# The recurrence's preparation with k and q left unscaled, and a reordered front, in a two-layer decoder kernel

## The chip, the cores and the metric

One Trainium2 chip, one core of it. The engines are TensorE (PE), VectorE (DVE), ScalarE (ACT), GpSimd (POOL) and SyncE (SP), whose queue issues the DMAs. The metric is the device time of one execution in microseconds: before the change 811.32 us, the median of three runs (810.12 to 814.31).

## The reference

A decoder of two layers over x of shape (16, 128, 128): 16 sequences (B) of 128 tokens (S) and 128 features (D), 16 heads of 8. The change lies in the first attention (a convolved, gated delta rule) and reaches into the code of the recurrence after it, which the kernel runs beside it. Cut to what matters:

```python
hidden = layernorm(x)
p20 = rmsnorm(p20_scan(hidden, decay_log, theta), vnorm_scale)   # complex scan: rotate, scan, rotate back
p20_q, p20_k, p20_v = split(p20 @ p20c_W)
q_in, k_in, v_in, dec_in, beta_in, gate_in = split(hidden @ ctrl_W + ctrl_b)
q_in, k_in, v_in = silu(causal_conv4(...))                       # four taps each
queries, keys, values = q_in + ramp * p20_q, k_in + ramp * p20_k, v_in + ramp * p20_v
g, beta = log_sigmoid(dec_in), sigmoid(beta_in)
q, k = l2norm(q), l2norm(k)          # x * rsqrt(sum(x*x) + 1e-6)
for t in range(128):
    state = state * exp(g_t)
    v_err = (v_t - state @ k_t) * beta_t
    state = state + outer(k_t, v_err)
    o_t = state @ q_t * 8 ** -0.5
normed_reads = rmsnorm(o, mnorm_scale)
x = x + sigmoid(gate_in) * (concat(normed_reads, p20) @ out_W + out_b)
```

## The kernel before

The program is a row of blocks; in each, every engine has its own instruction list, in written order, and semaphores join them. Nothing is planned at run time: the order of the source is the order on the engine.

The first block (`attn0_front`) works feature-major, in four chunks of 512 columns (4 sequences of 128 tokens). It normalises x, turns it (`xnT`), and makes three products with `ctrl_W` (k, q, v) that ScalarE copies with a bias into padded tiles (`f_pad`, L418). GpSimd builds tables of cosine and sine (`cosT`, `sinT`) by doubling, 1, 2, 4 ... 64 columns wide (L307 to L318), and then the diagonal matrices `f_diag` with which TensorE convolves v (L350). VectorE convolves k and q with four taps each (`conv`, L473 and L475, 2048 elements a row). Around the scan VectorE multiplies with the tables: L485 to L489 per chunk, then, after TensorE has swapped each pair of features (`swapped_z`, L355), the "y" products L494 to L496. ScalarE squares y, TensorE sums it over the features (L361), ScalarE takes the root, VectorE the reciprocal (L507), TensorE spreads it over the partitions (L379), VectorE makes `npT` (L511). The tail (decay and beta of every head, L367, L500) and the output gate (L374, L504) stand on VectorE between the q convolution and the reciprocal. Last come twelve products with `p20c_W` (L391) and their sums with the convolved k, v, q (L522); each of the three is stored to DRAM and loaded again head-major (`heads_k`, `heads_v`, `heads_q`): partition = (sequence, pair of heads), the rest head, feature, token.

The second block (`recurrences`) first prepares on VectorE: sums of squares of k (`fold`, L949 to L955), `hist[..., 8]` = v times beta (L960), the reciprocal root of the sums (L963), k scaled (L965), its copy `kt` with the token outermost (in the profile `oT`, L966), and `kbt` = k times minus decay times beta (L967, `r_kbt`). Then follow 128 steps, each with a multiplication, a reduction, an outer product and an addition per half of the heads (L1019, L1024, L1027, L1033), and on ScalarE the decayed state (L865). Other work is hung into given steps `t` of this loop on every engine: q's squares and fold (t = 0 and 6), its scaling into `qt` (t = 10 and 12), copies of turned x (`xT`) and of turned weights, the scans of the context, and, 6 to 50 steps behind each chunk of 16 tokens, the read of the states with q, its rms norm, the output product, and the second recurrence. The reads are GpSimd's (`read`, L707 to L715, half a chunk at a time; the last chunk is VectorE's), as is the power -0.5 (L734). The first read waits for q, for the constants loaded late (`later`) and for the rates made of them (L697).

## Time and profile before

| | |
|---|---|
| median of three runs | 811.32 us |
| profiled execution | 816.37 us, of which the span 814.4 us |
| VectorE busy | 600.1 us, 74% of the span |
| TensorE / ScalarE / GpSimd busy | 72% / 50% / 32% |
| first block | to about 92 us |
| preparation of the recurrence, from k's landing | 98.07 to 118.03 us |
| loop of 128 steps | from 118 us on |

Busy shares say how much of the span an engine was executing. They don't say what ends the program: for that, the idle times inside a stretch count, with the name behind the arrow that tells what ended them. The profiled execution ran 5 us longer than the median, so differences are taken within it and then carried over.

### The profile page before, as it was taken

Reading aid. Unit: us, or ns where it says so; the run is one execution under the profiler, and the core shown is the slowest. Engines: PE = TensorE matmul, PEld = TensorE weight load, DVE = VectorE, ACT = ScalarE, POOL = GpSimd, SP = SyncE. Lnnn points to the kernel's source line nnn. Section 1 sums busy time; section 2 is a strip of 40 time slices with the busy share of each in tenths; the row PEclk is TensorE's granted clock in tenths of the full one; section 3 lists DMA queues with packets and bytes.
Section 4 is the critical chain, followed back from the end, with each engine's and each line's share of the span. In section 5 each row is a group of like instructions: output and inputs, shape, how many; then the busy total and the mean of one; then the engine's idle time right before and its main releaser. Section 6 shows DMA issues by size and latency. Waiting matters only on the chain. (4 is left out here: it accounts for less than half of the span.)

```text
span 814.4 us, 15454 instructions
## 1 busy us (share of the span) xinstructions
PE 588.1 (72%) x5442; PEld 343.6 (42%) x5442; DVE 600.1 (74%) x2037; ACT 406.1 (50%) x855; POOL 262.0 (32%) x347
## 2 busy tenths in 40 slices
PE   2698510457888788897245799988999985999264
PEld 1246310335665566566113366664433331556112
DVE  6588589998899989762877468848288884453887
ACT  3515125445454545222164557646488872776154
POOL 6900001666675655210000200001299991002000
PEclk9989955669899989998558779989699995999655
DMA  3000762000000000000100000000000000000001
GB/s 77 0 1 0 233 182 56 0 15 14 14 1 15 14 14 2 14 14 0 53 0 0 1 4 4 4 4 1 0 1 1 1 0 1 2 2 2 1 0 52
DMA packets 36687, 16.28 MB, mean 20 GB/s; under 512 B 21570, under 2 KB 34434, under 8 KB 36226
## 3 DMA queue, kind: packets, MB, share of 16 engines
q1 hardware_dynamic: 36610, 15.29, 7.5%
q8 instruction: 43, 0.70, 0.3%
q14 instruction: 34, 0.28, 0.1%
HBM read 10.05 MB, written 5.24 MB: 19 GB/s over the span
## 5 line engine op out<-in xcount | busy, mean ns | idle before, releaser
L540 PE MATMUL ps<-bandmask,identb 128*128 128x256 bf16 (+1 forms) x864 | 144.7, 304 | 4.6 <-DVE r_minus_A L1048 4.6
L865 ACT ACTIVATE r_decayed<-r_hist,gb 128x64 f32<-128x64 f32 x256 | 75.2, 340 | 72.1 <-DVE r_hist L1033 70.2
L540 PEld LDWEIGHTS ps<-bandmask,identb 128*128 128x128 bf16 x864 | 87.3, 114 | 50.4 <-issue 33.5
L765 PE MATMUL ps<-ctrl_W,WT 128*128 128x16 f32 x254 | 48.6, 267 | 30.2 <-DVE ctrl_W L1042 28.3
L765 PEld LDWEIGHTS ps<-ctrl_W,WT 128*128 128x128 f32 x254 | 43.5, 203 | 60.9 <-DVE ctrl_W L1042 54.6
L899 ACT ACTIVATE ctrl_W<-ps 128x16 f32<-128x16 f32 x128 | 23.4, 183 | 73.0 <-PE ps L765 58.0
L2029 DVE TENSOR_REDUCE tops<-ps 128x8 f32<-128x1024 f32 x32 | 39.2, 1225 | 18.2 <-PE ps L1915 18.2
L2008 POOL TENSOR_TENSOR t_halves<-t_e 128x512 f32<-128x512 f32 x32 | 40.8, 1276 | 30.4 <-ACT t_e L1979 29.9
L1033 DVE TENSOR_TENSOR r_hist<-r_decayed,ps 128x64 f32<-128x64 f32 x256 | 46.1, 215 | 5.2 <-ACT r_decayed L865 3.5
L1019 DVE TENSOR_TENSOR r_prod<-r_hist,ps 128x72 f32<-128x72 f32 x256 | 46.3, 222 | 0.4
L1024 DVE TENSOR_REDUCE ps<-r_prod 128x8 f32<-128x72 f32 x256 | 46.5, 227 | 0.0
L707 POOL TENSOR_TENSOR r_hist<-r_hist,r_qt 128x512 f32<-128x512 f32 x28 | 34.1, 1240 | 36.9 <-DVE r_hist L1033 24.6
L1027 DVE TENSOR_TENSOR ps<-ps,oT 128x64 f32<-128x64 f32 x256 | 46.0, 225 | 0.0
L1042 DVE TENSOR_TENSOR ctrl_W<-ctrl_W,r_gate 128x16 f32<-128x16 f32 x127 | 26.8, 211 | 23.0 <-ACT ctrl_W L899 22.3
L1775 ACT ACTIVATE de<-ps 128x1024 f32<-128x1024 f32 x32 | 32.6, 1021 | 22.3 <-PE ps L1723 22.3
L734 POOL TENSOR_TENSOR r_inverse<-r_ms,r_half 128x32 f32<-128x32 f32 x8 | 43.5, 5432 | 0.7
L2011 POOL TENSOR_TENSOR t_halves<-xn 128x512 f32<-128x512 f32 x32 | 40.7, 1270 | 5.4 <-ACT xn L1988 4.3
L2033 DVE TENSOR_REDUCE t_zz<-t_halves 128x16 f32<-128x1024 f32 x32 | 38.6, 1209 | 2.1 <-POOL t_halves L2011 2.1
L1915 PE MATMUL ps<-k,qT 32*128 32x512 f32 x128 | 38.0, 671 | 1.4 <-DVE minus_one L2024 1.4
L1933 PE MATMUL ps<-minus_one,topT 32*128 32x512 f32 x128 | 37.1, 656 | 0.4 <-ACT topT L1983 0.4
L1650 DVE TENSOR_REDUCE btop_t<-ps 128x8 f32<-128x512 f32 x32 | 22.0, 688 | 20.4 <-PE ps L1534 20.4
L1979 ACT ACTIVATE t_e<-ps 128x1024 f32<-128x1024 f32 x32 | 32.8, 1025 | 7.4 <-PE ps L1933 5.1
(419 smaller groups left out, 1391.2 us busy)
## 6 DMA issues: line engine op xcount, KB each, us to landing
qkv_dram<-f_qkv SPq DMA_DIRECT2D x3, 1024.0 KB, 6.4
heads_k<-qkv_dram SPq DMA_DIRECT2D x1, 1024.0 KB, 7.9
heads_v<-qkv_dram SPq DMA_DIRECT2D x1, 1024.0 KB, 9.8
heads_q<-qkv_dram SPq DMA_DIRECT2D x1, 1024.0 KB, 5.1
o_dram<-heads_q SPq DMA_DIRECT2D x8, 128.0 KB, 1.7
r_oT<-o_dram SPq DMA_DIRECT2D x8, 128.0 KB, 2.8
out_dram<-x_res SPq DMA_DIRECT2D x4, 256.0 KB, 2.4
xnT<-in_L_ffn_w_dram SPq DMA_DIRECT2D x2, 256.0 KB, 3.5
```

The costliest lines, as they stand in the source:

```text
L540: nc.tensor.matmul(out, K.identb[:, :], K.bandmask[:, 0:out.shape[-1] // S, :].rearrange("p a k -> p (a k)"), start=start, stop=True, skip ...
L734: g.tensor_tensor(out=inverse[:, :, :], in0=ms[:, :, :], in1=half[:, :, :], op=ALU.pow).then_inc(s["o_inverse"], 1)
L765: nc.tensor.matmul(step_cols(n), K.wt["L0_xattn_A"], gs[:, n % 2, :], start=False, stop=True, skip_group_check=True).then_inc(s["fed"], 1)
L865: nc.scalar.activation(decayed[:, h, :, :], hist[:, t, h, :, 0:HD], ACT.Copy, scale=gam[:, h, t:t + 1]).then_inc(s["decayed"], 1)
L1019: V.tensor_tensor(out=prod[:, h, :, :], in0=hist[:, t, h, :, :], in1=kb_near[:, t % CH, h, :].unsqueeze(1).to_broadcast([P, HD, W]), op=AL ...
L1024: V.tensor_reduce(err[:, h, :], prod[:, h, :, :], AX.X, ALU.add).then_inc(s["step"], 1)
L1027: V.tensor_tensor(out=outer[:, h, :, :], in0=err[:, h, :].unsqueeze(2).to_broadcast([P, HD, HD]), in1=kt[:, t, h, :].unsqueeze(1).to_broad ...
L1033: V.tensor_tensor(out=hist[:, t + 1, h, :, 0:HD], in0=decayed[:, h, :, :], in1=outer[:, h, :, :], op=ALU.add).then_inc(s["step"], 1)
L2008: g.tensor_tensor(out=halves[n % 3][:, 0, :, :], in0=e[u][:, :, 0:S // 2], in1=e[u][:, :, S // 2:], op=ALU.add).then_inc(s["folded"], 1)
L2011: g.tensor_tensor(out=halves[n % 3][:, 1, :, :], in0=e2[u][:, :, 0:S // 2], in1=e2[u][:, :, S // 2:], op=ALU.add).then_inc(s["folded2"], 1)
L2029: V.tensor_reduce(tops(n), scores_of(n).rearrange("p (a h) k -> p a h k", a=2), AX.X, ALU.max).then_inc(s["top"], 1)
L2033: V.tensor_reduce(zz[:, :, (n - 3) * UH:(n - 2) * UH], halves[n % 3][:, :, :, :], AX.X, ALU.add).then_inc(s["sums"], 1)
```

## The change

In the front, GpSimd stops its doubling at 32 columns and VectorE makes the last two doublings and the sign, ahead of the k convolution. The products for tail and gate move up on TensorE, ahead of the v convolution; the tail's addition moves up on VectorE, ahead of the rotation; the gate's addition goes, since ScalarE applies the sigmoid straight from PSUM with the bias. The q convolution is split into its taps, which stand between the y products and around the reciprocal.

In the recurrence k isn't scaled. With r = 1 / (sum of k squares + 1e-6), `kbt` gets k times (minus decay times beta times r), and the value column gets v times beta times the root of r; so the error carries the missing factors and `kt` is k as loaded, turned by ScalarE (in the profile `oT`). VectorE makes both products for the first 32 tokens (`HEAD`), GpSimd for the other 96. q isn't scaled either: the norm after the read cancels the factor, only its epsilon takes q's squares (`q_eps`), and `out_W` takes a factor of the root of 8. The scaling of q and the tile `qt` go, and the reads take q head-major as it was loaded. The copies of x, weights and context move to later steps.

```diff
@@ -303,7 +305,7 @@
   m = 1
-  while m < S:
+  while m < S // 4:
     p.add(g.tensor_scalar(m1[:, 0:m], sinT[:, 0:m], C["sin"], None, ALU.mult))
...
@@ -318,7 +320,7 @@
     m *= 2
-  g.tensor_scalar(sinT[:, :], sinT[:, :], C["sign"], None, ALU.mult).then_inc(s["tables"], 1)
+  assert p.n == 2 + 11 * POOL_DOUBLINGS
...
@@ -342,10 +344,21 @@
       ctrl(i, c)
+  pe.wait_ge(s["ctrl_in"], 3 * NC)
+  for b in range(B):
+    last = nc.tensor.matmul(K.bank[0][:, b * 2 * H:(b + 1) * 2 * H], K.xnT[:, b * S:(b + 1) * S],
+                K.ctrl_W[:, 3 * D:3 * D + 2 * H], start=True, stop=True)
+  last.then_inc(s["tail_mm"], 1)
+  for c in range(NC):
+    if c == NC - 1:
+      pe.wait_ge(s["tail_in"], 1)
+    nc.tensor.matmul(K.bank[(c + 1) % NC][:, :], K.ctrl_W[:, 3 * D + 2 * H:3 * D + TAIL],
+            K.xnT[:, c * CT:(c + 1) * CT], start=True, stop=True).then_inc(s["gate_mm"], 1)
   pe.wait_ge(s["diag"], KCONV)
...
-    pe.wait_ge(s["ctrl_in"], 2 * NC + c + 1)
+    pe.wait_ge(s["gate_sig"], NC if c == 0 else c)
     for k in range(KCONV):
...
@@ -381,7 +382,7 @@
       last.then_inc(s["rs_spread"], 1)
-  pe.wait_ge(s["gate_in"], NC)
+  pe.wait_ge(s["silu_v"], NC)
   for n, i in enumerate(STORE):
...
@@ -420,6 +421,15 @@
   for c in range(NC):
+    act.wait_ge(s["gate_mm"], c + 1)
+    nc.scalar.activation(K.gT[:, :, c * BC:(c + 1) * BC].rearrange("p t b -> p b t"), bank3((c + 1) % NC), ACT.Sigmoid,
+              bias=C["gate_b"]).then_inc(s["gate_sig"], 1)
+  act.wait_ge(s["tail_in"], 1)
+  nc.scalar.activation(gb_tok[:, :, :, :].rearrange("p k b h -> p b k h"), K.tail[:, :, 0:2 * H].rearrange(
+    "p b (k h) -> p b k h", k=2), ACT.Sigmoid).then_inc(s["tail_sig"], 1)
+  act.wait_ge(s["conv"], 4)
+  nc.scalar.activation(qkv[0][:, :, :], qkv[0][:, :, :], ACT.Silu).then_inc(s["silu_in"], 1)
+  for c in range(NC):
     act.wait_ge(s["conv_v"], c + 1)
...
@@ -428,13 +438,8 @@
             bias=K.eps5[:, 1:2]).then_inc(s["ms_std"], 1)
-  for i in range(2):
-    act.wait_ge(s["conv"], 4 * (i + 1))
-    nc.scalar.activation(qkv[i][:, :, :], qkv[i][:, :, :], ACT.Silu).then_inc(s["silu_in"], 1)
-  act.wait_ge(s["gate_in"], NC)
-  nc.scalar.activation(gb_tok[:, :, :, :].rearrange("p k b h -> p b k h"), K.tail[:, :, 0:2 * H].rearrange(
-    "p b (k h) -> p b k h", k=2), ACT.Sigmoid).then_inc(s["tail_sig"], 1)
-  nc.scalar.activation(K.gT[:, :, :], K.gT[:, :, :], ACT.Sigmoid).then_inc(s["gate_sig"], 1)
+  act.wait_ge(s["conv"], 8)
+  nc.scalar.activation(qkv[1][:, :, :], qkv[1][:, :, :], ACT.Silu).then_inc(s["silu_in"], 1)
   act.wait_ge(s["gb_transposed"], 1)
...
@@ -475,9 +480,23 @@
       dve.wait_ge(s["conv"], 4 * i + k + 1)
+  dve.wait_ge(s["loops"], 2 + 11 * POOL_DOUBLINGS)
+  for m in (S // 4, S // 2):
+    v.add(V.tensor_scalar(m1[:, 0:m], sinT[:, 0:m], C["sin"], None, ALU.mult))
+    v.add(V.tensor_scalar(m2[:, 0:m], cosT[:, 0:m], C["sin"], None, ALU.mult))
+    v.add(V.tensor_tensor(out=C["sin2"], in0=C["sin"], in1=C["sin"], op=ALU.mult))
+    v.add(V.tensor_tensor(out=C["angle_k"], in0=C["sin"], in1=C["cos"], op=ALU.mult))
+    v.link(V.tensor_tensor(out=C["cos2"], in0=C["cos"], in1=C["cos"], op=ALU.mult))
+    v.add(V.scalar_tensor_tensor(cosT[:, m:2 * m], cosT[:, 0:m], C["cos"], m1[:, 0:m], ALU.mult, ALU.subtract))
+    v.link(V.scalar_tensor_tensor(sinT[:, m:2 * m], sinT[:, 0:m], C["cos"], m2[:, 0:m], ALU.mult, ALU.add))
+    v.add(V.tensor_tensor(out=C["sin"], in0=C["angle_k"], in1=C["angle_k"], op=ALU.add))
+    v.link(V.tensor_tensor(out=C["cos"], in0=C["cos2"], in1=C["sin2"], op=ALU.subtract))
+  v.link(V.tensor_scalar(sinT[:, :], sinT[:, :], C["sign"], None, ALU.mult))
   conv(0)
-  dve.wait_ge(s["tables"], 1)
+  dve.wait_ge(s["tail_mm"], 1)
+  V.tensor_tensor(out=K.tail[:, :, :], in0=K.bank[0][:, :].rearrange("p (b c) -> p b c", c=2 * H),
+          in1=K.tail_b[:, :].unsqueeze(1).to_broadcast([P, B, 2 * H]), op=ALU.add).then_inc(s["tail_in"], 1)
   for c in range(NC):
...
@@ -490,21 +509,17 @@
   for c in range(NC):
+    if c >= 2:
+      conv(1, (c - 2,))
     dve.wait_ge(s["swapped_z"], c + 1)
...
             op=ALU.subtract).then_inc(s["y_ready"], 1)
-  conv(1)
-  dve.wait_ge(s["tail_mm"], 1)
-  V.tensor_tensor(out=K.tail[:, :, :], in0=K.bank[0][:, :].rearrange("p (b c) -> p b c", c=2 * H),
-          in1=K.tail_b[:, :].unsqueeze(1).to_broadcast([P, B, 2 * H]), op=ALU.add).then_inc(s["tail_in"], 1)
-  for c in range(NC):
-    dve.wait_ge(s["gate_mm"], c + 1)
-    V.tensor_scalar(K.gT[:, :, c * BC:(c + 1) * BC].rearrange("p t b -> p b t"), bank3((c + 1) % NC), C["gate_b"], None,
-            ALU.add).then_inc(s["gate_in"], 1)
+  conv(1, (2,))
   dve.wait_ge(s["ms_std"], 1)
   V.reciprocal(msr[:, 1, :], msr[:, 0, :]).then_inc(s["rs_ready"], 1)
+  conv(1, (3,))
   dve.wait_ge(s["y_ready"], NC)
...
@@ -629,7 +644,7 @@
-return qt[:, c0:c0 + n, h, :].unsqueeze(2).to_broadcast([P, n, HD, HD])
+return q[:, h, :, c0:c0 + n].rearrange("p c t -> p t c").unsqueeze(2).to_broadcast([P, n, HD, HD])
...
@@ -690,13 +705,23 @@
   g.memset(mean_col[:, :], 1.0 / D).then_inc(s["consts"], 1)
+  pool.wait_ge(s["k_scaled"], 7)
+  for h in range(2):
+    g.tensor_tensor(out=kbt[:, HEAD:S, h, 0:HD].rearrange("p t c -> p c t"), in0=k[:, h, :, HEAD:S],
+            in1=gbt[:, h, HEAD:S].unsqueeze(1).to_broadcast([P, HD, S - HEAD]),
+            op=ALU.mult).then_inc(s["k_rest"], 1)
+  for h in range(2):
+    g.tensor_tensor(out=hist[:, HEAD:S, h, :, HD].rearrange("p t c -> p c t"), in0=vv[:, h, :, HEAD:S],
+            in1=rk[:, h, HEAD:S].unsqueeze(1).to_broadcast([P, HD, S - HEAD]),
+            op=ALU.mult).then_inc(s["k_rest"], 1)
   p = Steps(pool, s["rates"])
...
   pool.wait_ge(s["half"], 1)
-  pool.wait_ge(s["q_scaled"], 1)
+  pool.wait_ge(K.loaded[1], 16)
+  pool.wait_ge(s["q_eps"], 1)
...
@@ -727,7 +752,8 @@
       pool.wait_ge(s["read_sums"], c + 1)
-      g.tensor_scalar(ms[:, :, :], ms[:, :, :], 1.0 / HD, 1e-6, ALU.mult, ALU.add).then_inc(s["mean_sq"], 1)
+      g.tensor_tensor(out=ms[:, :, :], in0=ms[:, :, :], in1=q_eps[:, :, c * CH:(c + 1) * CH],
+              op=ALU.add).then_inc(s["mean_sq"], 1)
       pool.wait_ge(s["mean_sq"], c + 1)
...
@@ -851,8 +877,9 @@
   nc.scalar.activation(sq[:, :, :, :], k[:, :, :, :], ACT.Square).then_inc(s["k_sq"], 1)
-  act.wait_ge(s["k_squares"], 1)
-  nc.scalar.activation(rk[:, :, :], rk[:, :, :], ACT.Sqrt, bias=K.eps5[:, 1:2]).then_inc(s["k_std"], 1)
+  nc.scalar.activation(by_head(kt[:, :, :, :]), k[:, :, :, :], ACT.Copy).then_inc(s["k_turned"], 1)
+  act.wait_ge(s["k_inverse"], 1)
+  nc.scalar.activation(rk[:, :, :], rk2[:, :, :], ACT.Sqrt).then_inc(s["k_root"], 1)
   weights = [(K.WT[:, 4 * g:min(4 * g + 4, len(WN)), :].rearrange("p a c -> p (a c)"),
...
@@ -869,22 +896,19 @@
       nc.scalar.activation(sq[:, :, :, :], q[:, :, :, :], ACT.Square).then_inc(s["q_sq"], 1)
-    if t == 8:
-      act.wait_ge(s["q_squares"], 1)
-      nc.scalar.activation(rq[:, :, :], rq[:, :, :], ACT.Sqrt, bias=K.eps5[:, 1:2]).then_inc(s["q_std"], 1)
-    if 1 <= t <= NC:
-      c = t - 1
-      act.wait_ge(s["k_scaled"], 8)
+    if 10 <= t < 10 + NC:
+      c = t - 10
+      act.wait_ge(s["k_rest"], 4)
       act.wait_ge(s["x_turned"], c + 1)
...
                 K.bank[X_BANKS[c]][:, :].rearrange("p (b t) -> p b t", t=S), ACT.Copy).then_inc(s["xT"], 1)
-    if 9 <= t < 9 + len(weights):
+    if 14 <= t < 14 + len(weights):
       act.wait_ge(s["wt_done"], 1)
-      dst, src = weights[t - 9]
+      dst, src = weights[t - 14]
       nc.scalar.activation(dst, src, ACT.Copy).then_inc(s["wt_evac"], 1)
-    if 16 <= t < 16 + NC:
-      c = t - 16
+    if 20 <= t < 20 + NC:
+      c = t - 20
       act.wait_ge(s["q_squares"], 1)
...
@@ -954,17 +978,23 @@
   dve.wait_ge(s["k_sq"], 1)
-  fold(sq, s["k_fold"], rk, s["k_squares"])
+  fold(sq, s["k_fold"], rk2, s["k_squares"])
+  dve.wait_ge(s["k_squares"], 1)
+  V.tensor_scalar(rk2[:, :, :], rk2[:, :, :], 1e-6, None, ALU.add).then_inc(s["k_eps"], 1)
+  dve.wait_ge(s["k_eps"], 1)
+  V.reciprocal(rk2[:, :, :], rk2[:, :, :]).then_inc(s["k_inverse"], 1)
+  dve.wait_ge(s["k_inverse"], 1)
+  pre.link(V.tensor_tensor(out=gbt[:, :, :], in0=gbt[:, :, :], in1=rk2[:, :, :], op=ALU.mult))
+  pre.add(V.tensor_tensor(out=by_head(kbt[:, 0:HEAD, :, 0:HD]), in0=k[:, :, :, 0:HEAD], in1=heads(gbt[:, :, 0:HEAD]),
+              op=ALU.mult))
+  dve.wait_ge(s["k_root"], 1)
   dve.wait_ge(K.loaded[2], 16)
+  pre.link(V.tensor_tensor(out=rk[:, :, :], in0=rk[:, :, :], in1=bet, op=ALU.mult))
   for h in range(2):
-    pre.add(V.tensor_tensor(out=hist[:, 0:S, h, :, HD].rearrange("p t c -> p c t"), in0=vv[:, h, :, :],
-                in1=bet[:, h, :].unsqueeze(1).to_broadcast([P, HD, S]), op=ALU.mult))
-  dve.wait_ge(s["k_std"], 1)
-  V.reciprocal(rk[:, :, :], rk[:, :, :]).then_inc(s["k_inverse"], 1)
-  dve.wait_ge(s["k_inverse"], 1)
-  pre.link(V.tensor_tensor(out=k[:, :, :, :], in0=k[:, :, :, :], in1=heads(rk[:, :, :]), op=ALU.mult))
-  pre.add(V.tensor_copy(by_head(kt[:, :, :, :]), k[:, :, :, :]))
-  pre.link(V.tensor_tensor(out=by_head(kbt[:, :, :, 0:HD]), in0=k[:, :, :, :], in1=heads(gbt[:, :, :]), op=ALU.mult))
+    pre.add(V.tensor_tensor(out=hist[:, 0:HEAD, h, :, HD].rearrange("p t c -> p c t"), in0=vv[:, h, :, 0:HEAD],
+                in1=rk[:, h, 0:HEAD].unsqueeze(1).to_broadcast([P, HD, HEAD]), op=ALU.mult))
+  pre.wait()
+  dve.wait_ge(s["k_turned"], 1)
   assert pre.n == 8
...
@@ -1000,15 +1030,13 @@
       dve.wait_ge(s["q_sq"], 1)
-      fold(sq, s["q_fold"], rq, s["q_squares"])
-    if t == 10:
-      dve.wait_ge(s["q_std"], 1)
-      pre.link(V.reciprocal(rq[:, :, :], rq[:, :, :]))
-      V.tensor_scalar(rq[:, :, :], rq[:, :, :], HD ** -0.5, None, ALU.mult).then_inc(s["q_inverse"], 1)
-    if t == 12:
-      dve.wait_ge(s["q_inverse"], 1)
-      V.tensor_tensor(out=by_head(qt[:, :, :, :]), in0=q[:, :, :, :], in1=heads(rq[:, :, :]),
-              op=ALU.mult).then_inc(s["q_scaled"], 1)
+      fold(sq, s["q_fold"], q_eps, s["q_squares"])
+      dve.wait_ge(s["q_squares"], 1)
+      V.tensor_scalar(q_eps[:, :, :], q_eps[:, :, :], 1e-6 * HD * HD, 1e-12 * HD * HD, ALU.mult,
+              ALU.add).then_inc(s["q_eps"], 1)
+    if t == HEAD:
+      dve.wait_ge(s["k_rest"], 4)
     for h in range(2 if t < S else 0):
...
@@ -1041,18 +1069,20 @@
               in1=gate[:, n // CH % 2, n % CH, :], op=ALU.mult).then_inc(s["gated"], 1)
-    if t == 20:
+    if t == 22:
       dve.wait_ge(s["later"], 16 * len(K.later))
       dve.wait_ge(s["wt_evac"], 6)
-      V.tensor_scalar(K.out_W[:, 0, :], K.out_W[:, 0, :], C["mnorm"], None, ALU.mult).then_inc(s["out_W"], 1)
+      V.tensor_scalar(K.out_W[:, 0, :], K.out_W[:, 0, :], C["mnorm"], HD ** 0.5, ALU.mult,
+              ALU.mult).then_inc(s["out_W"], 1)
       V.tensor_scalar(minus_A[:, :], K.wt["L0_xattn_A"], -1.0, None, ALU.mult).then_inc(s["minus_A"], 1)
-    if 22 <= t < 22 + NC:
-      c = t - 22
+    if 25 <= t < 25 + NC:
+      c = t - 25
       dve.wait_ge(s["rates"], 3)
...
     if t == S:
+      dve.wait_ge(K.loaded[1], 16)
       dve.wait_ge(s["step"], 8 * S)
```

TensorE's list in the first block, before, from the last swap on (`f_diag`: v convolution, `swap`: pairs of features swapped, 128x32: the tail, `ones`: sums over features, `msr`: the spread).

```order
L355 MATMUL ps<-f_v,swap 128x512
L361 MATMUL ps<-ones,f_v 128x128 x16
L367 MATMUL ps<-ctrl_W,xnT 128x32 x16
L374 MATMUL ps<-xnT,ctrl_W 128x512 x4
L379 MATMUL ps<-ident,msr 128x128 x16
L391 MATMUL ps<-npT,p20c_W 128x512 x12
```

And now, from the k and q and v products on:

```order
L335 MATMUL ps<-xnT,ctrl_W 128x512 x8
L349 MATMUL ps<-ctrl_W,xnT 128x32 x16
L356 MATMUL ps<-xnT,ctrl_W 128x512 x4
L363 MATMUL ps<-f_pad,f_diag 128x512 x4
L368 MATMUL ps<-f_v,swap 128x512
```

Tail (L349) and gate (L356) stand ahead of the first v convolution, and the sums are followed straight by the spread.

VectorE's list in the first block, before: from the last y products (L494 to L496) to `npT`.

```order
L494 TENSOR_TENSOR f_v<-ps,sinT 128x512
L495 TENSOR_TENSOR f_v<-f_v,cosT 128x512
L496 TENSOR_TENSOR f_v<-f_v 128x512
L473 TENSOR_SCALAR f_qkv<-f_pad,cols 128x2048
L475 SCALAR_TENSOR_TENSOR f_qkv<-f_pad,cols,f_qkv 128x2048 x3
L500 TENSOR_TENSOR tail<-ps,tail_b 128x512
L504 TENSOR_SCALAR gT<-ps,cols 128x4x128 x4
L507 RECIPROCAL msr<-msr 128x16
L511 SCALAR_TENSOR_TENSOR npT<-ps,cols,f_v 128x512 x4
```

And now, from the first q tap on:

```order
L478 TENSOR_SCALAR f_qkv<-f_pad,cols 128x2048
L515 TENSOR_TENSOR f_v<-ps,sinT 128x512
L516 TENSOR_TENSOR f_v<-f_v,cosT 128x512
L517 TENSOR_TENSOR f_v<-f_v 128x512
L480 SCALAR_TENSOR_TENSOR f_qkv<-f_pad,cols,f_qkv 128x2048
L515 TENSOR_TENSOR f_v<-ps,sinT 128x512
L516 TENSOR_TENSOR f_v<-f_v,cosT 128x512
L517 TENSOR_TENSOR f_v<-f_v 128x512
L480 SCALAR_TENSOR_TENSOR f_qkv<-f_pad,cols,f_qkv 128x2048
L521 RECIPROCAL msr<-msr 128x16
L480 SCALAR_TENSOR_TENSOR f_qkv<-f_pad,cols,f_qkv 128x2048
L526 SCALAR_TENSOR_TENSOR npT<-ps,cols,f_v 128x512 x4
```

Three of the four q taps are ahead of the reciprocal, one behind it; tail and gate are gone from here.

VectorE's list in the second block, before, from the folds of k to the copy with which step 0 begins (`heads_k`, `heads_v`: k and v as loaded; `oT`: `kt`).

```order
L949 TENSOR_TENSOR retained<-retained 128x2x512
L952 TENSOR_TENSOR retained<-retained 128x2x256
L955 TENSOR_TENSOR r_rk<-retained 128x256
L960 TENSOR_TENSOR r_hist<-heads_v,gb 128x8x128 x2
L963 RECIPROCAL r_rk<-r_rk 128x256
L965 TENSOR_TENSOR heads_k<-heads_k,r_rk 128x2048
L966 COPY oT<-heads_k 128x16x128
L967 TENSOR_TENSOR r_kbt<-heads_k,r_gbt 128x2x8x128
L1016 COPY ps<-r_kbt 128x288
```

And now:

```order
L973 TENSOR_TENSOR retained<-retained 128x2x512
L976 TENSOR_TENSOR retained<-retained 128x2x256
L979 TENSOR_TENSOR r_rk<-retained 128x256
L983 TENSOR_SCALAR r_rk<-r_rk 128x256
L985 RECIPROCAL r_rk<-r_rk 128x256
L987 TENSOR_TENSOR r_gbt<-r_gbt,r_rk 128x256
L988 TENSOR_TENSOR r_kbt<-heads_k,r_gbt 128x2x8x32
L992 TENSOR_TENSOR r_rk<-r_rk,gb 128x256
L994 TENSOR_TENSOR r_hist<-heads_v,r_rk 128x8x32 x2
L1044 COPY ps<-r_kbt 128x288
```

The products of 2048 elements are gone or a quarter of their size; five operations of 256 elements a row stand in their place.

## Rows read from the trace of the kernel before

**Rows 1.** Timeline, VectorE, front (start us, duration us, engine, line, operation, shapes, idle, releaser).

```profile
25.98 7.13 DVE L475 SCALAR_TENSOR_TENSOR f_qkv<-f_pad,cols,f_qkv 128x2048 f32<-128x2048 f32 x3
...
37.71 0.80 DVE L485 TENSOR_TENSOR f_v<-xnT,cosT 128x512 f32<-128x512 f32 x1 [4.61 <-POOL sinT L321]
...
50.71 0.69 DVE L494 TENSOR_TENSOR f_v<-ps,sinT 128x512 f32<-128x512 f32 x1
...
62.24 1.28 DVE L473 TENSOR_SCALAR f_qkv<-f_pad,cols 128x2048 f32<-128x2048 f32 x1
...
71.33 3.77 DVE L504 TENSOR_SCALAR gT<-ps,cols 128x512 f32<-128x512 f32 x4
```

**Rows 2.** Timeline, TensorE, front.

```profile
47.11 3.60 PE L350 MATMUL ps<-f_pad,f_diag 128*128 128x512 f32 x8
50.54 1.02 PE L355 MATMUL ps<-f_v,swap 128*128 128x512 f32 x2
...
64.17 3.66 PE L367 MATMUL ps<-ctrl_W,xnT 128*128 128x32 f32 x32
67.66 2.82 PE L374 MATMUL ps<-xnT,ctrl_W 128*128 128x512 f32 x6
...
75.23 5.47 PE L379 MATMUL ps<-ident,msr 128*128 128x128 f32 x32 [2.64 <-DVE msr L507]
80.54 10.46 PE L391 MATMUL ps<-npT,p20c_W 128*128 128x512 f32 x24
```

**Rows 3.** Busy time by window (stretch, length, PE, PEld, DVE, ACT, POOL, clock, DMA).

```profile
140.12:144.44 4.32, 1.39 (x7) 1.42 (x8) 4.32 (x33) 1.99 (x9) 4.02 (x5) 0.50 0.00 2
189.90:216.40 26.50, 22.02 (x148) 15.89 (x149) 24.21 (x148) 13.44 (x52) 17.13 (x20) 0.92 0.07 10
40.00:46.20 6.20, 5.81 (x8) 2.56 (x9) 6.10 (x8) 0.00 (x0) 0.34 (x1) 0.59 0.00 0
```

**Rows 4.** Timeline, ScalarE, front and start of the recurrence.

```profile
34.16 0.69 ACT L418 ACTIVATE f_pad<-ps,cols 128x512 f32<-128x512 f32 x1 [0.17 <-PE ps L333]
...
63.01 1.28 ACT L429 ACT_TABLE_LOAD   x1
...
98.07 1.91 ACT L853 ACTIVATE retained<-heads_k 128x2048 f32<-128x2048 f32 x1 [5.97 <-DMA heads_k<-qkv_dram]
...
122.62 1.02 ACT L880 ACTIVATE heads_k<-ps 128x512 f32<-128x512 f32 x1
```

**Rows 5.** Timeline, VectorE, preparation of the recurrence.

```profile
102.00 0.43 DVE L955 TENSOR_TENSOR r_rk<-retained 128x256 f32<-128x256 f32 x1
104.68 3.62 DVE L960 TENSOR_TENSOR r_hist<-heads_v,gb 128x1024 f32<-128x1024 f32 x2 [2.25 <-DMA heads_v<-qkv_dram]
108.16 1.72 DVE L963 RECIPROCAL r_rk<-r_rk 128x256 f32<-128x256 f32 x1
...
114.02 3.98 DVE L967 TENSOR_TENSOR r_kbt<-heads_k,r_gbt 128x2048 f32<-128x2048 f32 x1
118.03 0.46 DVE L1016 COPY ps<-r_kbt 128x288 f32<-128x288 f32 x1
```

**Rows 6.** Timeline, VectorE, q's scaling in the loop.

```profile
132.53 1.74 DVE L1006 RECIPROCAL r_rq<-r_rq 128x256 f32<-128x256 f32 x1
...
136.69 3.60 DVE L1010 TENSOR_TENSOR r_qt<-heads_q,r_rq 128x2048 f32<-128x2048 f32 x1
```

**Rows 7.** Timeline, GpSimd, tables and first read.

```profile
23.48 0.19 POOL L318 TENSOR_TENSOR cols<-cols 128x1 f32<-128x1 f32 x1
...
36.02 0.32 POOL L315 TENSOR_TENSOR cosT<-cosT,f_m 128x64 f32<-128x64 f32 x1
...
126.39 1.77 POOL L697 TENSOR_SCALAR ctrl_W<-ctrl_W,cols 128x512 f32<-128x512 f32 x1 [32.92 <-DMA clips<-in_L_ffn_clip_down_dram]
...
140.42 2.34 POOL L707 TENSOR_TENSOR r_hist<-r_hist,r_qt 128x512 f32<-128x512 f32 x2 [12.26 <-DVE r_prod L1019]
...
144.95 0.64 POOL L715 TENSOR_TENSOR heads_v<-r_hist 128x64 f32<-128x64 f32 x2
```

31 lines of the change are left out of this document (11 added, 20 removed).

## The prediction

> **What bounds the kernel now.** I read the windows table first, then each engine's timeline. In the recurrence VectorE is busy 24.21 us of a chunk's 26.5 us and GpSimd 17.13 us [rows 3]. The change leaves the steps of that loop alone; what it touches lies ahead of the loop and in its first 23 steps, where VectorE is also what everything waits for. The reader is to see three things. First, VectorE idles before the rotation, which waits 4.61 us for the GpSimd's sine table (idle and releaser stand in brackets) [rows 1]. Second, between the end of the y products (62.2 us) and the spreading matmuls at 75.23 us TensorE and ScalarE wait for VectorE, which runs the q convolution, the tail and the gates [rows 1, 2]. Third, k is in SBUF at 98.07 us, and step 0 begins only with the copy at 118.03 us: 19.96 us of preparation, nearly all on VectorE [rows 5].
>
> **The front, part by part.** I follow the new order with the old durations.
> GpSimd now ends its table work with the 16-wide doubling, whose last row is at 23.48 us [rows 7], so the table is half done at 23.7. VectorE takes the two last doublings and the sign, 19 small instructions. They aren't in the trace on this engine. Above: twice the GpSimd time of the whole last stage, 33.8 to 37.0 us, is 6.4, with the sign 7.0 us. Below: 0.07 us each, 1.4 us. I take 2.8, 0.15 us each, nearer to VectorE's own small rows. The k convolution (1.28 + 7.13 = 8.4 [rows 1]) then ends at 23.7 + 2.8 + 8.4 = 34.9. Even so it doesn't matter much, for the next instruction waits anyway: the tail matmuls follow the twelfth input copy of ScalarE, which ends at 34.16 + 0.69 = 34.85 [rows 4], and take 3.66 [rows 2], so the tail add starts at 38.6. The doublings may cost 6.5 us before they count; at their upper end the tail add comes 0.5 late. Its add costs 0.69, the same shape as a y product [rows 1]: the rotation starts at 39.3, 1.6 later than before (37.71).
> From there VectorE is the chain: rotation and scans 50.71 - 37.71 = 13.0, four y chunks of three 0.69 products with gaps, 2.1 each, 8.4, and ahead of the reciprocal three of the four q taps, 1.28 + 2.38 + 2.38 = 6.0 (a third of the 7.13 is 2.38). 39.3 + 13.0 + 8.4 + 6.0 = 66.7; reciprocal 0.2: 66.9. Before it was 75.2, so 8.3 is gained: the last tap, the tail add and the four gate adds (3.77 [rows 1]) leave the way, and the two idle times shrink, against the 3.6 of new idle before the tail add.
> Is something else late? The gate matmuls take 4 x 0.94 (from 2.82 for three) and end at 42.2 [rows 2]. The four gate sigmoids write transposed, as the 1.02 us copies of this shape do [rows 4], and end at about 43.5; the v convolution then runs 3.60 and a swap 1.0 per chunk [rows 2] in a cadence of 4.3, so the four swaps end at 48.1, 52.4, 56.7, 61.0. VectorE wants them at 52.3, 54.4, 57.7, 62.2. All in time, the last by 1.2. ScalarE ends the last square at 65.0, the sums end at 66.0, the root with its table load at 66.6, a hair before 66.7.
> TensorE: the spread took 80.54 - 75.23 = 5.31 [rows 2], at a low clock at first, after 2.6 us without work; 32 passes of about this kind took 3.66 with the tail. Now it has had the sums just before, so I take 3.9 and the first p20c product at 70.9; VectorE's last q tap ends at 69.4, its first product at 70.2, in time. 80.54 - 70.9 = **9.6 us** earlier; with a slow spread 8.2. ScalarE's q SiLU (69.4 to 71.3) is needed 7 us later. Stores and loads of k, v, q hang on these products and shift with them.
>
> **The preparation.** Counted in the old times, from k at 98.07. Sums of squares end at 102.43 as before [rows 5]. Then epsilon 0.3, reciprocal 1.72: 104.5. Gate x inverse 0.45: 104.95. The kbt product for 32 of 128 tokens is a quarter of 3.98, 1.0: 106.0. Beta x root 0.45: 106.4. Two v products for 32 tokens, a quarter of 3.62: 0.9, with waits 107.4. Gone: the scaling of k, its copy, and three quarters of two products. Three others must be ready. v has landed at 104.68 [rows 5]. ScalarE squares k (to 99.98), turns k into kt, a new operation: below, the 1.91 of a straight pass of this size; above, four times the 1.02 of a 512-wide transposed copy, 4.1; I take 3.6. With the table load of 1.28 [rows 4] and 0.5 for the root that ends at 99.98 + 3.6 + 1.28 + 0.5 = 105.4, in the upper case at 105.9. Needed at 106.0. Hidden either way. Step 0's copy stands at 107.5 instead of 118.03: **10.5 us**. Range 9 to 11.
>
> **The loop's first steps.** A step is 4.32 / 4 = 1.08 us [rows 3]. Gone are the reciprocal and scaling of q at step 10 (1.74 and about 0.3, 2.0) and the product at step 12 (136.69 to 140.12, where the windows row takes up the next step, 3.4) [rows 3, 6]; new is one epsilon operation of 0.3: 2.0 + 3.4 - 0.3 = 5.1 gained. Lost: GpSimd does the other 96 tokens, four products of 768 elements. 512 take 2.34 / 2 = 1.17 [rows 7], so 1.8 each, 7.2 in all, to 114.6. They are due at step 32 and at step 10: hidden. But the fold of q at step 6 starts about 114.5 and may meet the last of them; no row shows what that costs, so 0 to 1.8, a whole product; I take 0.2, as it is over by then.
> The stall I expect is at step 22. GpSimd starts reading only when the last constant has landed, 126.39, and its rates row is 1.77 [rows 7]. Before, step 12 at 140.12 came later; now this is what ends last. A read of half a chunk took from 140.42 to 144.95 + 0.64, 5.2 [rows 7], two of them with a gap: 128.2 to 133.4 to 138.7. Step 22 now begins at 107.9 + 22 x 1.08 + 3.1 (fold) + 1.3 (copies beside) = 136.0; ScalarE's square of the read chunk stands there in order and waits to 138.7, ahead of the decay of step 23, which VectorE wants at about 138.4 and gets at 139.8. 1.3 lost. So 5.1 - 0.2 - 1.3 = **3.6 us** (0 to 5). From there the loop is the old one; the transposes of the context come one step after their banks' last copy instead of two, under 0.3.
>
> **Weighed against the skill.** First, q is now read with 512 bytes between elements where it was packed. The 64-wide sums of the read, whose inputs stand 36 bytes apart, take 0.32 each, the packed 64-wide subtraction of the table 0.32 too [rows 7]: no cost seen, at a small size. The Trainium skill (GPSIMD Engine Reference, 7. Performance pitfalls for Q7 kernels) says that a read with steps over 8 bytes costs half as much again per element. By that rule the first operation of a read takes about 1.8 instead of 1.17. I give it a case below.
> Second, while GpSimd was busy 4.02 of 4.32 us the steps beside it kept their 1.08 [rows 3]. The Trainium skill (SBUF — State Buffer, Who interferes with whom) says that only a VectorE operation with two SBUF inputs or in a two-port mode contends, and then blocks whole. By that the moved 7.2 us are free but for the fold; with the rule's worst case the fold term is 1.8 instead of 0.2.
>
> **Sum.** 9.6 + 10.5 + 3.6 = 23.7 us. The profiled execution took 816.4, its span 814.4; 792.7 and 790.7 then. The median of the runs before is 811.3, 5 below the profiled one; the forecast is **787.6 us**. Own range: front 8 to 9.7, preparation 9 to 11, loop 0 to 5: 785 to 794.
>
> **Rivals.**
> A: strided reads on GpSimd. If each first operation grows by 0.6 us, the two reads ahead of step 22 end 2.4 later and the loop term is 1.2. In the steady loop GpSimd has 9.4 us free per chunk [rows 3], so the 2.4 more per chunk only lengthen collisions: seven chunks at up to 0.4, 2.8. Time 787.6 + 2.4 + 2.8 = 793. For it: the page's rule. Against: the 0.32 rows.
> B: new waits eat half. The clock in the window of the first v convolution was 0.59 [rows 3]; if it falls in the 1.3 us before it now, the first chunk is 2.4 slower, the swaps come late (+1.2), and the spread too stays slow (+1.4). If also kt costs far more than the copies say (+2) and step 22 waits 3 more, the gain is 16: 795. For it: three engines meet within 1.2 us. Against: each has its own reserve.
> C: slower than before. The strided first operation of GpSimd must be so slow that GpSimd becomes the bound of the loop. It runs four times per chunk; the free 9.4 us are used up at +2.35 us each, 3.5 instead of 1.17. From there each more microsecond costs 4 per chunk, 28 in seven. At 4.6 us each the loss is 31 and the time 787.6 + 31 = 818. For it only that the step has grown from packed to 512 bytes; against it, no row shows any factor like four.
> D: the change moves VectorE's work but the start of the recurrence hangs on loads. v lands at 104.68 [rows 5] and is now needed at 106.4, with 1.7 us to spare. If it came 3 later the gain would be 1.3 smaller: 789, in the range.
>
> **Chances.** Forecast 0.68, A 0.14, B and D 0.12, C 0.03, and 0.03 for no change, all terms failing at once. 0.5%, 4 us, is what a measurement of this kernel can tell. Faster by over that: 0.94; within 0.03; slower 0.03. The range for 8 in 10 takes the forecast's own, A, most of B, and 3 us below for waits whose end I have placed too late: 782 to 797.
>
> **What would show it.** Right: the tail add near 38.6 with idle before it released by TensorE; the reciprocal near 67; first p20c product near 71; step 0's copy 9.5 us behind k's landing (20.0 before); only half of GpSimd's time on k beside the first steps; a wait of ScalarE for GpSimd at step 22; 26.5 us per chunk as before; 768-wide products at 1.8. Wrong: L732 well over 1.2 us (A, C); v convolution's first chunk over 5 us, or a k copy over 4.2 (B); a chunk longer than before with no slower GpSimd row would be a cause that I haven't named.

## The result: half of the forecast gain

| | before | after |
|---|---|---|
| median | 810.72 us (4 runs, 809.44 to 814.31) | 798.81 us (4 runs, 795.47 to 801.0) |
| ratio to before, 95% interval | 1 | 0.987 (0.9824 to 0.9916) |
| profiled execution (span) | 816.37 us (814.4) | 797.23 us (795.5) |
| VectorE busy | 600.1 us (74%) | 594.5 us (75%) |
| step 0's copy after k landed | 19.96 us | 9.43 us |

The change gains 11.9 us of 810.7 by the medians, 1.5% (1.3% by the ratio). 787.6 was forecast, with a range of 782 to 797; 798.81 lies 1.8 above its upper end. Faster it is, but by half of what the sum said. The two large terms came out nearly as forecast. What was missing lies mostly in the loop, where the read of q was priced wrongly. Here and below, medians are over all executions, while ratios and intervals leave out those more than 1.5% above the fastest of the same kernel (five in all, three of them of the last kernel below).

The front on VectorE in the changed kernel (columns as in [rows 1]):

```profile
38.93 0.69 DVE L497 TENSOR_TENSOR tail<-ps,tail_b 128x512 f32<-128x512 f32 x1 [3.27 <-PE ps L349]
39.53 0.68 DVE L504 TENSOR_TENSOR f_v<-xnT,cosT 128x512 f32<-128x512 f32 x1
...
54.83 0.69 DVE L515 TENSOR_TENSOR f_v<-ps,sinT 128x512 f32<-128x512 f32 x1 [0.35 <-PE ps L368]
...
59.20 0.69 DVE L515 TENSOR_TENSOR f_v<-ps,sinT 128x512 f32<-128x512 f32 x1 [1.02 <-PE ps L368]
...
68.13 0.25 DVE L521 RECIPROCAL msr<-msr 128x16 f32<-128x16 f32 x1
...
96.53 1.12 DVE L988 TENSOR_TENSOR r_kbt<-heads_k,r_gbt 128x512 f32<-128x512 f32 x1
97.94 1.03 DVE L994 TENSOR_TENSOR r_hist<-heads_v,r_rk 128x256 f32<-128x256 f32 x2
99.00 0.46 DVE L1044 COPY ps<-r_kbt 128x288 f32<-128x288 f32 x1
...
128.16 3.04 DVE L1075 TENSOR_SCALAR out_W<-out_W,cols 128x128 f32<-128x128 f32 x1
...
310.92 3.73 DVE L1003 TENSOR_TENSOR r_hist<-r_hist,heads_q 128x1024 f32<-128x1024 f32 x2
```

The 4.61 us for the sine table [rows 1] are gone. The tail add starts at 38.93 (38.6 forecast) and the reciprocal at 68.13 (66.9). The products for 32 tokens take 1.12 and 1.03 where those for all 128 took 3.98 and 3.62 [rows 5]. The last two rows are the first signs of trouble: a scaling of 128x128 that took 3.04 us, and the last weighing of q, two operations in 3.73. The same two operations on the packed `r_qt` in the kernel before:

```profile
329.76 2.35 DVE L973 TENSOR_TENSOR r_hist<-r_hist,r_qt 128x1024 f32<-128x1024 f32 x2
```

TensorE in the front of the changed kernel:

```profile
34.00 4.82 PE L349 MATMUL ps<-ctrl_W,xnT 128*128 128x32 f32 x32 [0.78 <-ACT f_pad L419]
38.63 5.99 PE L356 MATMUL ps<-xnT,ctrl_W 128*128 128x512 f32 x8
45.98 3.67 PE L363 MATMUL ps<-f_pad,f_diag 128*128 128x512 f32 x8 [1.36 <-ACT gT L425]
...
68.44 3.84 PE L380 MATMUL ps<-ident,msr 128*128 128x128 f32 x32 [0.78 <-DVE msr L521]
72.11 10.46 PE L392 MATMUL ps<-npT,p20c_W 128*128 128x512 f32 x24
```

The tail product took 4.82, not the 3.66 of [rows 2], the gate product 5.99, not 3.76. Busy time by window of the changed kernel (columns as in [rows 3]) says why:

```profile
30.00:34.00 4.00, 3.22 (x9) 1.14 (x7) 3.93 (x3) 3.30 (x6) 0.00 (x0) 1.00 0.00 0
34.00:38.63 4.63, 4.63 (x32) 4.63 (x33) 1.66 (x1) 1.45 (x2) 0.00 (x0) 0.77 0.00 0
38.63:44.62 5.99, 5.99 (x9) 2.34 (x9) 5.59 (x8) 3.11 (x3) 0.00 (x0) 0.61 0.00 0
...
200.40:227.68 27.28, 21.37 (x155) 15.41 (x155) 25.55 (x155) 13.39 (x54) 18.59 (x19) 1.00 0.07 11
227.68:256.87 29.19, 23.06 (x151) 16.51 (x151) 25.50 (x154) 13.48 (x54) 18.59 (x19) 0.91 0.06 10
```

In the 4 us before, TensorE had been busy for 3.22 at a granted clock of 1.00; in the two stretches of these products, busy without a break, it was 0.77 and 0.61: the clock fell from its upper level (2.4 GHz) to its lower one (1.2 GHz) on the way, and these are means of the two. At their old place the tail's products ran at 1.00, as a window of the kernel before shows:

```profile
64.17:67.66 3.49, 3.49 (x35) 3.49 (x33) 3.45 (x2) 3.39 (x4) 0.00 (x0) 1.00 0.00 0
...
221.89:248.46 26.57, 22.02 (x158) 16.01 (x157) 24.68 (x155) 13.31 (x53) 17.09 (x19) 0.99 0.07 11
```

The other rows are whole chunks of the loop, 16 steps each. A chunk at full clock took 26.57 before and takes 27.28 now; GpSimd is busy 18.59 of it where it was 17.09. Of the eight chunks only the first behaves as forecast. GpSimd after the change:

```profile
98.62 3.70 POOL L710 TENSOR_TENSOR r_kbt<-heads_k,r_gbt 128x768 f32<-128x768 f32 x2 [14.23 <-DVE r_hist L994]
...
117.93 1.57 POOL L721 TENSOR_SCALAR ctrl_W<-ctrl_W,cols 128x512 f32<-128x512 f32 x1 [11.45 <-DMA clips<-in_L_ffn_clip_down_dram]
119.46 3.05 POOL L732 TENSOR_TENSOR r_hist<-r_hist,heads_q 128x512 f32<-128x512 f32 x2
...
125.24 3.11 POOL L732 TENSOR_TENSOR r_hist<-r_hist,heads_q 128x512 f32<-128x512 f32 x2
128.28 2.29 POOL L736 TENSOR_TENSOR r_hist<-r_hist 128x256 f32<-128x256 f32 x4
130.49 0.63 POOL L740 TENSOR_TENSOR heads_v<-r_hist 128x64 f32<-128x64 f32 x2
```

The 768-wide products of L710 take 1.85 each (1.8 forecast). But L732, the same product that took 2.34 for two on packed q [rows 7], takes 3.05 and 3.11 in the first two reads: 1.53 instead of 1.17 each in the first, 30% more. The start of every chunk, read off as step 0's copy and the copies of k that follow it every 16 steps, makes the table for all that follows:

| us | before | after |
|---|---|---|
| first p20c product | 80.54 | 72.11 |
| k landed | 98.07 | 89.57 |
| step 0's copy | 118.03 | 99.00 |
| steps 0 to 16, 16 to 32, 32 to 48 | 26.41, 24.27, 23.78 | 21.07, 27.73, 25.02 |
| the four chunks after | 29.40, 26.57, 26.55, 28.81 | 27.58, 27.28, 29.19, 27.29 |
| from the last such copy to the end of the recurrence | 85.8 | 88.0 |
| end of the recurrence | 389.6 | 372.2 |

### The profile page after: what moved, and what is told of

Same layout as the page of the kernel before. It is cut to its first block and busy times, and to the rows that moved or that the text cites. A ratio compares the mean times of both kernels' runs of the same rounds, so it can differ in the third digit from the quotient of the medians.

```text
span 795.5 us, 15460 instructions
## 1 busy us (share of the span) xinstructions
PE 585.7 (74%) x5442; PEld 342.1 (43%) x5442; DVE 594.5 (75%) x2051; ACT 409.6 (51%) x857; POOL 267.0 (34%) x328
## 5 line engine op out<-in xcount | busy, mean ns | idle before, releaser
L555 PEld LDWEIGHTS ps<-bandmask,identb 128*128 128x128 bf16 x864 | 87.7, 114 | 50.2 <-issue 28.4
L892 ACT ACTIVATE r_decayed<-r_hist,gb 128x64 f32<-128x64 f32 x256 | 74.9, 340 | 59.6 <-DVE r_hist L1061 58.2
L732 POOL TENSOR_TENSOR r_hist<-r_hist,heads_q 128x512 f32<-128x512 f32 x28 | 44.9, 1628 | 21.3 <-DVE r_hist L1061 21.3
L1070 DVE TENSOR_TENSOR ctrl_W<-ctrl_W,tail 128x16 f32<-128x16 f32 x127 | 32.4, 255 | 22.3 <-ACT ctrl_W L923 22.0
L760 POOL TENSOR_TENSOR r_inverse<-r_ms,r_half 128x32 f32<-128x32 f32 x8 | 43.5, 5441 | 0.6
L2063 DVE TENSOR_REDUCE t_zz<-t_halves 128x16 f32<-128x1024 f32 x32 | 38.6, 1210 | 2.1 <-POOL t_halves L2041 2.1
L2009 ACT ACTIVATE t_e<-ps 128x1024 f32<-128x1024 f32 x32 | 32.8, 1024 | 7.4 <-PE ps L1963 5.1
```

The costliest lines, as they stand in the source:

```text
L555: nc.tensor.matmul(out, K.identb[:, :], K.bandmask[:, 0:out.shape[-1] // S, :].rearrange("p a k -> p (a k)"), start=start, stop=True, skip ...
L732: g.tensor_tensor(out=hv, in0=hv, in1=q_of(h, i * HALF, HALF), op=ALU.mult).then_inc(s["folded"], 1)
L760: g.tensor_tensor(out=inverse[:, :, :], in0=ms[:, :, :], in1=half[:, :, :], op=ALU.pow).then_inc(s["o_inverse"], 1)
L892: nc.scalar.activation(decayed[:, h, :, :], hist[:, t, h, :, 0:HD], ACT.Copy, scale=gam[:, h, t:t + 1]).then_inc(s["decayed"], 1)
```

## The experiments

Two questions: which part of the gain is missing in the loop, and what does it cost. The theory after the result was strided q (every read of q takes its elements 512 bytes apart) plus a stall before step 32; the rival, that the loop's clock or the changed front takes it. Each kernel was timed against the kernel before, whose median was 813.53, 811.34 and 811.47 in the three series. A caution for all the medians below: what runs after the recurrence, which no edit here touches, took 416.3 to 426.2 us in the fourteen profiled executions. Where a mark inside the recurrence and a median disagree by a few us, the mark is what is read.

**The front alone, the recurrence alone.** One takes the old kernel with the new order of the front, the other the new kernel with the old front.

```diff
# e1: before.py with the front function of after.py
# e2: after.py with the front function of before.py
```

> The kernel before with the changed front alone. The profile of the changed kernel has the first p20c product 8.4 us earlier (80.54 to 72.11) and all later loads shift with it. Theory 'each part gives what its rows show and the parts add up': 8.4 us faster than before in the median, 802.3. Rival 'the front's gain is lost later' (the profiled pair differs by 18.9 us in span, the medians by 11.9, so some 7 us went somewhere): about 1 to 4 us faster.

> The changed kernel with the old front: the recurrence's part of the change alone. By the k_near copies the change gained 10.5 us at step 0, 15.9 at step 16 (24.4 less the front's 8.5), then lost again to 12.4 at step 32 and 9.0 at the end of the loop. Theory 'the parts add up': 9 us faster in span than before. Rival 'the medians say what is left': 811 - 12 + 8.4 = 807, that is 3.5 us faster only, and then the profiled run of before was an unusually long one.

Measured: the front alone 803.69 (0.9894, 0.9845 to 0.9943), its first p20c product at 71.37, 9.2 before the old 80.54. The recurrence alone 803.20 (0.9889, 0.9851 to 0.9928): step 0's copy 9.43 behind k, steps 0 to 16 in 21.27, 16 to 32 in 26.53. So the front gives about what its row says, and the loss sits in the new recurrence. The medians say 9.8 and 10.3 and don't add up to the 11.9 or 12 of both together. Their intervals reach about 4 us to either side. Steps 16 to 32 are 1.2 shorter than the 27.73 of the changed kernel, but a second profile of the changed kernel itself has 26.47 there (below), so that isn't the gap. It stays open.

**q read packed.** GpSimd's and VectorE's reads take the packed copy of k in place of q; the kernel leaves q's values out.

```diff
-            return q[:, h, :, c0:c0 + n].rearrange("p c t -> p t c").unsqueeze(2).to_broadcast([P, n, HD, HD])
+            return kt[:, c0:c0 + n, h, :].unsqueeze(2).to_broadcast([P, n, HD, HD])
```

> The changed kernel, with the reads multiplying by k's packed copy (tokens outermost) in place of q with 512 bytes between elements; q itself is left out of the product. Theory 'strided reads on GpSimd cost the loop': the first operation of a read falls from 1.53 to 1.17 us, VectorE's gate x state products (mean 255 ns) go back to 211 ns, and the loop is 3 to 6 us shorter. Rival 'the read's length only eats GpSimd's slack': the rows change and the total doesn't, within 1 us.

Measured: 787.40, ratio 0.9682 (0.9634 to 0.9729). The full-clock chunk was back at 26.6, the last stretch at 86.2 (88.0 in the changed kernel). The two profiled spans are 7.9 apart (795.5 and 787.6), the medians 11 to 14. Most of the missing gain is in this one argument's stride, or hangs on it. The stall stayed: step 32 came 57.4 behind k.

**The stride alone, in the old kernel.** The old kernel reads k, 512 bytes apart, in place of its packed q (here too q's values are left out).

```diff
-            return qt[:, c0:c0 + n, h, :].unsqueeze(2).to_broadcast([P, n, HD, HD])
+            return k[:, h, :, c0:c0 + n].rearrange("p c t -> p t c").unsqueeze(2).to_broadcast([P, n, HD, HD])
```

> The kernel before, with the reads multiplying by k as it lies (512 bytes between elements) in place of the packed scaled q; the packed q is still made and then not used. Theory 'strided reads cost the loop': the first operation of a read 1.53 in place of 1.17 us, a steady chunk 27.3 in place of 26.6, 4 to 6 us slower than before. Rival 'the longer chunks come from something else in the changed loop': chunks stay at 26.6, within 1 us of before.

Measured: 819.04, ratio 1.0105 (1.006 to 1.0149), so +7.7 on the median with nothing else changed. The costliest groups of this kernel (busy time, mean ns, idle before and its releasers) show the same 1.6 us of GpSimd in it as in the changed one:

```profile
L707 POOL TENSOR_TENSOR r_hist<-r_hist,heads_k 128x512 f32<-128x512 f32 x28 | 44.0, 1593 | 34.3 <-DVE r_hist L1033 22.1 <-DVE r_prod L1019 12.2
```

Its steady chunk took 27.24 and its last stretch 87.7. Its steps 16 to 32 took 26.12 for 24.27, steps 32 to 48 24.99 for 23.78; with four chunks of 0.7 and the last stretch that makes about 8. So the cost of strided reads is shown alone and sized: 7.7 us by the medians, where rival A had 2.4 for the first two reads and 2.8 for all chunks.

**GpSimd reads before the constants.** GpSimd's first read is put ahead of its wait for the last constant and the two rows of `rates`.

```diff
-                pool.wait_ge(s["later"], 16 * len(K.later))
-                p.add(g.tensor_scalar(rates[:, :, :], rates[:, :, :], C["xdecay"], None, ALU.mult))
...
+                            if i == 0:
+                                pool.wait_ge(s["later"], 16 * len(K.later))
+                                p.add(g.tensor_scalar(rates[:, :, :], rates[:, :, :], C["xdecay"], None, ALU.mult))
```

> The changed kernel with GpSimd's first half-chunk read ahead of its wait for the late constants and of the rates. The first read then starts near step 9, 110.7 us, the rates at 117.9, the second read at step 16. Theory 'constants end last at step 22': ScalarE's wait for the read (2.9 us) and VectorE's out_W scaling of 3.04 us (0.48 before) go, 3 us faster. Rival 'another wait takes its place (context copies, the bank turns)': under 1 us.

Measured: 795.59, ratio 0.9783 (0.9743 to 0.9824). GpSimd in this kernel:

```profile
111.60 3.08 POOL L730 TENSOR_TENSOR r_hist<-r_hist,heads_q 128x512 f32<-128x512 f32 x2 [5.77 <-DVE r_prod L1048]
...
126.40 0.63 POOL L738 TENSOR_TENSOR heads_v<-r_hist 128x64 f32<-128x64 f32 x2
```

The second read ends at 127.03, 38.1 behind k's landing instead of 41.55, and steps 16 to 32 take 24.97 instead of 27.73. L732 still costs 1.54, so the stall and the stride are two causes. The long scaling went with it: VectorE's row of the same kernel is 0.28 again.

```profile
127.54 0.28 DVE L1076 TENSOR_SCALAR out_W<-out_W,cols 128x128 f32<-128x128 f32 x1
```

**The long scaling moved.** To ask whether those 3.04 us are a loss of their own, they are moved two steps on.

```diff
-                    if t == 22:
+                    if t == 24:
```

> The changed kernel with VectorE's scaling of out_W and A at step 24 instead of 22. In the profile of the changed kernel that scaling took 3.04 us and ended with GpSimd's second read at 131.1, and ScalarE's square waited for the same read to 131.16. Theory 'the late read is the cause, and the blocked scaling only hides the same time': the mark at step 32 moves by less than 0.5 us. Rival 'the block is a cause of its own': 2.5 us faster at step 32.

Measured: 796.27, ratio 0.9796 (0.9749 to 0.9844); from k's landing to step 32 58.2 us, as in the changed kernel (58.2). The median is 2.5 and 5.0 us below the two medians of the changed kernel (798.81 above, 801.27 below) although the mark didn't move. VectorE of this kernel:

```profile
131.11 0.46 DVE L1061 TENSOR_TENSOR r_hist<-r_decayed,ps 128x64 f32<-128x64 f32 x2 [2.82 <-ACT r_decayed L892]
...
133.06 0.28 DVE L1075 TENSOR_SCALAR out_W<-out_W,cols 128x128 f32<-128x128 f32 x1
```

Moved, the scaling takes 0.28 and VectorE idles 2.82 at the same place. ScalarE's square waits for GpSimd in either kernel, as in the changed one (timeline, ScalarE):

```profile
131.16 0.42 ACT L929 ACTIVATE r_gbt<-heads_v 128x256 f32<-128x256 f32 x1 [2.88 <-POOL heads_v L740]
```

So the 3.04 hides the same wait for GpSimd's read, and the cause is the one forecast: the read that ends last, behind the constants.

**The changed kernel again,** to have it on the same chip as the others.

```diff
# no edit
```

> The changed kernel again, on the chip and with the runs of before that the next three share. In the second job the old kernel's eleven runs spread from 807.7 to 816.9, and the two halves of the change gave 9.8 and 10.3 us. Theory 'the parts add up and the first pair of medians was loose': 17 to 20 us faster, ratio 0.976 to 0.979. Rival 'the halves overlap': 12 us faster, 0.985.

Measured: 801.27, ratio 0.9875 (0.984 to 0.991); profiled span 795.2, step 32 reached 56.95 behind k, where the first profile had 58.23. Steps 16 to 32 took 26.47, so what they lose against the 24.27 before is 2.2 us here and 3.5 in the first profile. It goes with the constants: GpSimd's rates started 27.1 us behind k here and 28.4 there, and its second read ended 40.3 and 41.55 behind k. Of the two gains expected, 17 to 20 us or 12, the second is the nearer: 10.1. Of its chunks two were long. One of them by window (columns as before):

```profile
201.90:232.70 30.80, 24.16 (x154) 17.30 (x153) 26.92 (x155) 13.26 (x53) 18.51 (x19) 0.89 0.06 10
```

3.5 us longer than 27.28, at a granted clock of 0.89.

**Half of the tokens on VectorE,** to see if the products moved to GpSimd are free.

```diff
-        HEAD = 2 * CH
+        HEAD = S // 2
```

> The changed kernel with 64 tokens prepared by VectorE instead of 32, so GpSimd has 64 in place of 96. The prediction's terms: kbt for 32 tokens took 1.0, v for 32 tokens 0.9; so step 0 comes 1.9 us later (101.1 instead of 99.0 after the same k) and GpSimd's own products shrink from 7.2 to 4.9 us, which are hidden. 2 us slower than the changed kernel. Rival 'GpSimd's products beside the first steps slow them': less than 1 us slower, as what is added ahead is saved beside.

Measured: 795.88, ratio 0.9818 (0.9783 to 0.9852). Step 0's copy comes 11.3 behind k (9.43 with 32 tokens), but step 32 at 57.2, not later than the changed kernel's 57.0 to 58.2: what the start loses, the stall gives back. The expectation, 2 us slower, was wrong. By the medians it is even 5.4 faster than the changed kernel in the same series (795.88 and 801.27); no mark of the profiles accounts for that.

**Both causes removed, q's values kept.** The early read as above, and ScalarE packs q in pieces of 8 tokens, one every 8 steps, into a ring of 32 tokens (room for it comes from a ring of four output chunks).

```diff
+        qt = sb("r_qt", [P, 2 * CH, 2, HD])
...
-            return q[:, h, :, c0:c0 + n].rearrange("p c t -> p t c").unsqueeze(2).to_broadcast([P, n, HD, HD])
+            return qt[:, c0 % (2 * CH):c0 % (2 * CH) + n, h, :].unsqueeze(2).to_broadcast([P, n, HD, HD])
...
+                    if t < S and t % HALF == HALF - 2:
+                        i = t // HALF
+                        if i >= 4:
+                            act.wait_ge(s["reads"], 2 * (i - 3))
+                        nc.scalar.activation(by_head(qt[:, i % 4 * HALF:(i % 4 + 1) * HALF, :, :]), q[:, :, :, i * HALF:(i + 1) * HALF],
+                                             ACT.Copy).then_inc(s["q_turned"], 1)
```

> The changed kernel with both repairs and the right values: GpSimd's first read ahead of its wait for the constants, and q packed by ScalarE in pieces of 8 tokens (16 copies of 128 elements a row, one at steps 6, 14, 22 and so on) into a small ring from which the reads take it. Theory: the two causes are separate and ScalarE has the room beside its 0.59 us per 1.08 us step, so chunks are 26.6 again and step 22 doesn't stall: 7 to 9 us faster than the changed kernel, about 786. Rival 'ScalarE's extra copies delay the decay or the second recurrence's tanh': 3 to 4 us only.

Measured: 787.0, ratio 0.972 (0.9685 to 0.9754). GpSimd of this kernel:

```profile
122.93 2.34 POOL L732 TENSOR_TENSOR r_hist<-r_hist,r_qt 128x512 f32<-128x512 f32 x2 [2.91 <-DVE r_hist L1070]
```

and one of its chunks:

```profile
196.80:223.30 26.50, 21.29 (x153) 15.37 (x153) 24.41 (x154) 13.73 (x56) 17.13 (x19) 1.00 0.04 9
```

GpSimd is back at 1.17 a product and 17.13 a chunk, VectorE at 24.41. ScalarE's pieces cost it 0.3 per chunk (13.73 for 13.39) and delay nobody.

**The same again, once with 64 tokens.** The first runs it once more; the second asks whether `HEAD` is free where no stall absorbs it.

```diff
# e12: as above, no further edit
# e10: as above, and
-        HEAD = 2 * CH
+        HEAD = S // 2
```

> The early, packed kernel again beside the three above, for the comparison with e10 on the same chip. 24 us faster than before, 787, if the first measurement was not a lucky one; 18 to 20 if it was.

> The early, packed kernel with 64 instead of 32 tokens prepared by VectorE. Theory 'with 32 the time saved ahead of step 0 was lost again at step 22, so more tokens on VectorE cost nothing there; without that stall they cost what their products take': 1.9 to 2.3 us slower than the early, packed kernel. Rival 'GpSimd's products cost the first steps something': no difference, within 0.7.

Measured: 786.08, ratio 0.9698 (0.9647 to 0.9749), and for 64 tokens 792.23 (0.9737, 0.9677 to 0.9797). Step 32 comes 55.6 and 57.4 behind k: without the stall the 32 more tokens cost 1.8. The medians are 6.2 apart, 5.3 without the longest execution; the further 3 to 4 us are in no early mark. The profiled execution with 64 tokens (span 796.4) was the longest of its six: it had two low-clock chunks, 28.04 and 28.39, and the part after the recurrence took 426.2 us, 4.1 more than with 32 tokens.

**More filling matmuls,** to see if the low-clock chunks are what separates strided from packed beyond the rows.

```diff
-                        keep_busy(nc, K, half_bank((n // CH + 1) % 2, 1), 6 if t < S else 4, start=False)
+                        keep_busy(nc, K, half_bank((n // CH + 1) % 2, 1), 7 if t < S else 4, start=False)
```

> The changed kernel with seven instead of six filler products of TensorE in each step of the loop. The records show stretches at the lower clock (1.2 GHz) in the loop, none to two per execution, and the chunk in which one lies is 2 to 3.5 us longer. Theory 'the strided reads leave TensorE idle a little longer in a step and so more low stretches': with more filler the chunks are all 27.3, and the median falls by 2 to 4 us. Rival 'the filler delays the second recurrence's product': every chunk longer by up to 2 us, and slower.

Measured: 803.27 (791.1 to 806.29), ratio 0.9829 (0.9753 to 0.9905). Its profile has no long chunk, all steady ones 27.6 to 28.0 (27.28 with less filling), and a span of 789.3, while its other executions reach 806.29. The profiled one was the fastest of six, so it can't tell what the others held. Whether more filling avoids the low clock stays open; faster it isn't shown to be.

## Why the forecast missed, point by point

**The front: 9.6 forecast, 8.4 found.** The step that failed is the price of TensorE's work at its new place. The tail and gate products were taken at 3.66 and 3.76 from a stretch where the granted clock was 1.00. Where they now stand, right behind the busy stretch of the input products, it was 0.77 and then 0.61, and they took 4.82 and 5.99. Hence the v convolution at 45.98 (43.5 by the forecast), and VectorE waiting 0.35 and 1.02 for the swaps. The other executions with the new front agree: where the gate product ran at 0.69 to 0.74 the first p20c product stood at 71.2 to 71.6, where it ran at 0.57 to 0.64, at 71.8 to 72.6. Rival B had the size of this (+1.2) by another way: it put the low clock into the v convolution, whose first chunk took 3.67 at full clock. B's slow spread didn't come either: 3.84 for the 3.9 taken. The doublings on VectorE took 3.4 us (23.76 to 27.18) for 2.8 and cost nothing, as said.

**The preparation: 10.5 forecast, 10.53 found** (19.96 less 9.43). The copy `kt` on ScalarE took 3.71 (3.6 taken). **q's scaling out of the loop: 5.1 forecast, 5.3 found** (26.41 less 21.07). Whether the fold of q suffers beside GpSimd's products wasn't put to the test: the last of them ended at 105.87 (102.27 + 3.60) and the fold began at 106.12.

**The stall before step 32: 1.3 forecast, 3.5 found (2.2 in the second profile).** The place, the waiter (ScalarE's square, 2.88) and the cause were as said. Mis-sized was the read's end: 131.12, 41.55 behind k, where the forecast's 138.7 was 40.6 behind it. Two reads on strided q took 11.66 (119.46 to 131.12) where the forecast had 10.5, so part of this stall, too, is the stride. VectorE also came to the wait earlier than placed; with the scaling moved it idled 2.82. The remaining 0.7 is no stall: the two kernels with the early read still need 24.97 and 24.95 for steps 16 to 32. It is mostly on two scans of the context. The scans stand three steps later now, and the last two of them run beside GpSimd's third read, which is longer too:

```profile
138.75 3.95 POOL L732 TENSOR_TENSOR r_hist<-r_hist,heads_q 128x512 f32<-128x512 f32 x2
...
139.68 1.69 DVE L1082 TENSOR_TENSOR_SCAN retained<-ctrl_W,retained 128x512 f32<-128x512 f32 x1
142.34 1.43 DVE L1082 TENSOR_TENSOR_SCAN retained<-ctrl_W,retained 128x512 f32<-128x512 f32 x1
```

In the kernel before all four took 1.22, and GpSimd's third read began only after them, at 162.91:

```profile
160.28 1.22 DVE L1053 TENSOR_TENSOR_SCAN retained<-ctrl_W,retained 128x512 f32<-128x512 f32 x1
```

Those two scans are 0.7 longer together. For the later transposes of the context the forecast had "under 0.3", for the scans nothing.

**The strided read: nothing in the forecast, 6 to 8 found.** This is the step that failed most. The price was put aside on rows of 64 elements at steps of 36 bytes (0.32 and 0.32) [rows 7]. They had the wrong size and the wrong step, and spoke for one engine of the two that read q at that step (VectorE reads it in the last chunk). Measured at 512 bytes: 1.53 for 1.17, 30% more. The Trainium skill (GPSIMD Engine Reference, 7. Performance pitfalls for Q7 kernels) has half as much again for steps over 8 bytes; its direction held here, with 30% in its place. Rival A took up to 0.4 a chunk for longer collisions, 2.8 in seven; it was 0.7 in a chunk at full clock. That price is paid on VectorE. In the changed kernel the 16 gate products of a chunk are longer, windows with that line alone:

```profile
200.40:227.68 27.28, 5.16 (x16) 1.00 0.07 11
```

and in the kernel before:

```profile
221.89:248.46 26.57, 3.83 (x16) 0.99 0.07 11
```

and in the kernel before with nothing changed but the stride:

```profile
223.83:251.07 27.24, 5.15 (x16) 0.98 0.07 11
```

5.16 and 5.15 for 3.83: 1.3 us more of VectorE in the chunk, of which 0.7 reaches its length. (Most of the rest comes back: one product of the read's result took 0.41 instead of 0.96, and VectorE idled 0.34 less before another.) In the changed kernel with packed reads the same window gives 3.58 and a chunk of 26.6. So the stride makes them grow, which is shown. By what way is an inference: they are products with both inputs in SBUF, beside a GpSimd that is busy 18.59 us of the chunk and not 17.09. It agrees with the Trainium skill (SBUF — State Buffer, Who interferes with whom), by which just such VectorE operations contend with GpSimd; the forecast used that rule for the moved products only and not for the read that had changed. The sum by stages: 4 x 0.7 = 2.8 in the steady chunks, 1.2 in steps 32 to 48, and 2.2 in the last stretch (88.0 for 85.8), 1.4 of which is VectorE's own weighing with q 512 bytes apart, 3.73 for 2.35, a price that the forecast didn't ask for. These are 6.2. The old kernel with strided reads says 7.7 by its medians, and it has 1.9 from steps 16 to 32 in it too.

**From one profile to the median.** The stages of the two profiles give 8.5 + 10.5 + 5.3 - 3.5 - 1.2 - 2.8 - 2.2 = 14.6, but the ends of the recurrence lie 17.4 apart, above all since the profile before had two long chunks (29.40, 28.81) and the one after one (29.19). The medians say 11.9, and 10.9 over all executions of the study (811.5 and 800.6), so that one profile of each kernel overstates the gain. The forecast carried the 23.7 from a profile 5 us above the median straight over to it, and had no term for such low-clock chunks. With both causes removed, the medians say 24.5 (811.5 less 787.0): the forecast's 787.6 is met by a kernel that the change didn't make.

**The chances.** 0.68 stood on the own range of 785 to 794 and 0.14 on A. A happened, with a late TensorE in the front of B's size, and at about twice A's price behind step 32 (6.2 for 2.8); 793 was too low. What the range lacked was the upper bound of an operation that no row of before showed: VectorE's reads at 512 bytes.

**Open.** With packed reads the changed kernel gained about 13 (800.6 to 787.4), while the strided old kernel lost 7.7. Of four profiles with the new recurrence and packed reads, two had low-clock chunks (one of 28.67, and 28.04 and 28.39), two had none; of seven with strided reads six had one or two above 29. But the kernel before, whose reads are packed, had two as well (29.40, 28.81). Whether strided reads bring on low clock or this is chance, the runs don't settle.

## What to carry to other kernels

When a scaling or a copy is removed, look at what shape its consumers now read. A packed copy made once can be cheaper than the same data read at a step of 512 bytes in every later operation, and its cost is to be sought at the engine beside as well. A row that bears out "no cost" must have the size, the step and the engine of the operation in question; without such a row, both ends stay in the range. And of work moved to another place, the granted clock of the new place is part of its price.

## What the hardware showed unexpectedly

- A VectorE scaling of 128x128 took 3.04 us, starting at 128.16 and ending as GpSimd's read did; in other kernels 1.79, 2.24, 1.60 and 1.83, always with the same end, and 0.28 where the read was over. It sat through six GpSimd operations in a row (four of L736, two of L740), not one. But that isn't so each time: in the kernel before (150.36) and in the one with the new recurrence alone (137.24) it took 0.48 and 0.47 in the midst of such a row and ended with one operation of it. What decides between the two is open.
- VectorE's 1024-wide products with one input at steps of 512 bytes took 1.87 each, 1.18 packed: 59% more, against GpSimd's 30%.
- ScalarE's copy of 2048 elements to a turned layout took 3.71 where a straight pass takes 1.91 [rows 4].
- In the front of the changed kernel TensorE's clock fell to 1.2 GHz (granted 0.50 from 36.5 to 43.3) although the engine had worked since 15.2 us with one pause of 0.78. What lets it fall there the runs don't show.
- Low-clock chunks, 1.5 to 3.9 us longer at a granted clock of 0.84 to 0.91, came none to two in an execution. They are not the whole of the 13 us between the executions of one kernel (805.6 to 818.7 in 37 of the kernel before): the part after the recurrence alone took 416.3 us at a mean granted clock of 0.831 in one profile and 426.2 at 0.810 in another.
